# ScalarE instead of VectorE normalizes the node tiles of the dense pass, with loads, stores and shifts in another order

## The edit

The write of `HN`, one VectorE operation on 128x512, becomes eight ScalarE operations on 128x64 each, `Relu` with the row's reciprocal root as the scale. VectorE keeps the reciprocal. ScalarE's new part stands behind the roots and ahead of `node_out`, and VectorE's next subtraction into the same `xcn` buffer now waits for it. SyncE's part is reordered: a tile's store is followed by the load of the tile eight further on, half a step at a time; the source rows are loaded two steps ahead; and the stores of `HS` and `MTG` come one step earlier in its order. GpSimd adds the row to the two node tiles ahead of the source rows, where it did so behind them. A semaphore of the set-up is replaced by the one that VectorE's chained operations use.

```diff
--- before.py
+++ after.py
@@ -203,8 +203,8 @@
         s_built, s_pad, s_raw, s_wts = sems("built", "pad_written", "raw_loaded", "weights_loaded")
         s_rows, s_rowsT, s_idx, s_wcat, s_set = sems(
             "rows_ready", "rows_turned", "indices_ready", "weights_stacked", "setup_step")
-        s_oh, s_hist, s_pre, s_preT, s_dsq, s_aux = sems(
-            "onehot_ready", "onehot_counted", "rowsum_ready", "prefix_ready", "deg_root", "aux_ready")
+        s_oh, s_hist, s_pre, s_preT, s_dsq = sems(
+            "onehot_ready", "onehot_counted", "rowsum_ready", "prefix_ready", "deg_root")
         s_xl, s_xw = slots("x_loaded", 4), slots("xx_stored", 4)
         s_xcp, s_xau = sems("x_copied", "aux_copied")
         s_xd = slots("dst_gathered", len(XD_CHUNKS))
@@ -249,14 +249,14 @@
             "g1_cells", "g1_flags", "g1_turned", "g1_turned_copied", "g1_scanned", "g1_carried", "g1_result_turned",
             "g1_result_copied")
         s_nl, s_nw = slots("node_loaded", 8), slots("node_stored", 4)
-        s_n1, s_nrow, s_nnrm, s_nsq, s_nfin = sems(
-            "node_x1", "node_centred", "node_normal_step", "node_deviation", "node_final")
+        s_n1, s_hn, s_nrow, s_nnrm, s_nsq, s_nfin = sems(
+            "node_x1", "node_normalized", "node_centred", "node_normal_step", "node_deviation", "node_final")
         s_nT, s_nTS, s_hm, s_hr, s_gm, s_ot, s_oT = sems(
             "node_turned", "node_turned_copied", "hidden_sum", "hidden_out", "node_product", "node_relu", "node_rows")
         s_dg = sem("degree_step")
 
         def n_nrm_at(n, part):
-            return 3 * n + {"ssq": 1, "rstd": 2, "h": 3}[part]
+            return 2 * n + {"ssq": 1, "rstd": 2}[part]
 
 
         q_g, q_ld = slots("agg_gathered", 4), slots("dst_rows_loaded", 4)
@@ -299,13 +299,14 @@
             for n in range(NG - 2, NG + 2):
                 step(n, n % 4, n // 4 + 1)
 
-        def pairs(eng, step, lag):
+
+        def pairs(eng, step, lag, late=0):
             for n in range(8):
                 step(n, n % 4, n // 4 + 1)
-            with eng.Fori(2, NQ // 4) as q:
+            with eng.Fori(2, NQ // 4 - late) as q:
                 for j in range(4):
                     step(4 * q + j, j, q + 1)
-            for n in range(NQ - 1, NQ + lag):
+            for n in range(NQ - 1 - 4 * late, NQ + lag):
                 step(n, n % 4, n // 4 + 1)
 
 
@@ -484,35 +485,46 @@
                         return last, tiles[x][0:LASTP, :, :].rearrange("p r c -> p (r c)")
                     return slab(table, n), tiles[x][:, :, :].rearrange("p r c -> p (r c)")
 
+                def load_node(t, x):
+                    rows_dram, rows_here = rows_of(t, x, x_g, X1, x_last)
+                    sp.dma_start(rows_here, rows_dram).then_inc(s_nl[x], 16)
+
+                def load_src(n, j):
+                    need(sp, s_row, s_row_at(n - 2, "x1"))
+                    held(sp)
+                    sp.dma_start(XSL[j % 2][:, :, :].rearrange("p k c -> p (k c)"), slab(xs_g, NQ - 1 - n)).then_inc(s_xsl[j % 2], 16)
+
+
                 def step(n, j, rounds):
-                    if not outside(n, NQ):
-                        need(sp, s_row, s_row_at(n - 2, "x1"))
-                        held(sp)
-                        sp.dma_start(XSL[j % 2][:, :, :].rearrange("p k c -> p (k c)"), slab(xs_g, NQ - 1 - n)).then_inc(s_xsl[j % 2], 16)
-                        for half in range(2):
-                            t, x = tile_at(n, j, half, 0)
-                            need(sp, s_nfin, t - 7)
-                            rows_dram, rows_here = rows_of(t, x, x_g, X1, x_last)
-                            sp.dma_start(rows_here, rows_dram).then_inc(s_nl[x], 16)
-                    m, i, _ = back(n, j, rounds, 2)
-                    if not outside(m, NQ):
-                        sp.wait_ge(s_nrm, s_nrm_at(m, "hs"))
-                        for h in range(2):
-                            held(sp)
-                            sp.dma_start(slab(hss_g, NG - 2 - 2 * m + h).rearrange("p (k c) -> p k c", c=C), HS[i % 2][:, :, h, :]).then_inc(s_hw[i % 2], 16)
-                    m, i, _ = back(n, j, rounds, 4)
-                    if not outside(m, NQ):
-                        sp.wait_ge(s_mt, m + 1)
-                        for h in range(2):
-                            held(sp)
-                            sp.dma_start(slab(ag_g, NG - 2 - 2 * m + h), MTG[i % 2][:, h, :, :].rearrange("p k c -> p (k c)")).then_inc(s_aw[i % 2], 16)
-                        for half in range(2):
-                            t, x = tile_at(m, i, half, 0)
+                    for half in range(2):
+                        t, x = tile_at(n, j, half, 4)
+                        if not outside(t, ND):
                             sp.wait_ge(s_nfin, t + 1)
                             rows_dram, rows_here = rows_of(t, x % 4, out_g, OB, out_last)
                             sp.dma_start(rows_dram, rows_here).then_inc(s_nw[x % 4], 16)
-
-                pairs(sp, step, 4)
+                            t, x = tile_at(n, j, half, -4)
+                            if not outside(t, ND):
+                                load_node(t, x)
+                        if half and not outside(n + 2, NQ):
+                            load_src(n + 2, (j + 2) % 4)
+                        m, i, _ = back(n, j, rounds, 1)
+                        if not half and not outside(m, NQ):
+                            sp.wait_ge(s_nrm, s_nrm_at(m, "hs"))
+                            for h in range(2):
+                                held(sp)
+                                sp.dma_start(slab(hss_g, NG - 2 - 2 * m + h).rearrange("p (k c) -> p k c", c=C), HS[i % 2][:, :, h, :]).then_inc(s_hw[i % 2], 16)
+                        m, i, _ = back(n, j, rounds, 3)
+                        if half and not outside(m, NQ):
+                            sp.wait_ge(s_mt, m + 1)
+                            for h in range(2):
+                                held(sp)
+                                sp.dma_start(slab(ag_g, NG - 2 - 2 * m + h), MTG[i % 2][:, h, :, :].rearrange("p k c -> p (k c)")).then_inc(s_aw[i % 2], 16)
+
+                load_src(0, 0)
+                for t in range(8):
+                    load_node(t, t)
+                load_src(1, 1)
+                pairs(sp, step, 3, late=1)
                 for s in range(2):
                     sp.wait_ge(s_hw[s], 32 * last_round(s, 2, NQ))
                     sp.wait_ge(s_aw[s], 32 * last_round(s, 2, NQ))
@@ -607,12 +619,12 @@
                 for h in (1, 0):
                     for k in range(K):
                         gather(E2G[j][:, k, h, :], e2, eidx[:, NG - 2 - 2 * n + h, 1, k:k + 1], c_g[j])
-                pool.wait_ge(s_xsl[n % 2], 16 * (n // 2 + 1))
-                pool.tensor_tensor(XSL[n % 2][:, :, :], XSL[n % 2][:, :, :], bnrow[:, 1:2, :].to_broadcast([P, 2 * K, C]), ALU.add).then_inc(s_xs1, 1)
                 for half in range(2):
                     t, u = tile_at(n, j, half, 0)
                     pool.wait_ge(s_nl[u], 16 * (t // 8 + 1))
                     pool.tensor_tensor(X1[u][:, :, :], X1[u][:, :, :], bnrow[:, 1:2, :].to_broadcast([P, R, C]), ALU.add).then_inc(s_n1, 1)
+                pool.wait_ge(s_xsl[n % 2], 16 * (n // 2 + 1))
+                pool.tensor_tensor(XSL[n % 2][:, :, :], XSL[n % 2][:, :, :], bnrow[:, 1:2, :].to_broadcast([P, 2 * K, C]), ALU.add).then_inc(s_xs1, 1)
 
 
             for s in range(2):
@@ -740,6 +752,13 @@
                 act.wait_ge(s_nnrm, n_nrm_at(t, "ssq"))
                 act.activation(lnn[x % 2][:, 3, :], lnn[x % 2][:, 2, :], ACT.Sqrt, bias=eps[:, :], scale=1.0 / C).then_inc(s_nsq, 1)
 
+            def node_normal(t, x):
+                act.wait_ge(s_nnrm, n_nrm_at(t, "rstd"))
+                need(act, s_nT, t)
+                for r in range(R):
+                    last = act.activation(HN[:, r, :], xcn[x % 2][:, r, :], ACT.Relu, scale=lnn[x % 2][:, 4, r:r + 1])
+                last.then_inc(s_hn, 1)
+
             def node_turned(t, x):
                 act.wait_ge(s_nT, t + 1)
                 need(act, s_hm, 2 * t - 2)
@@ -792,6 +811,7 @@
                     node(node_root, 0)
                     if half:
                         src(src_root, 0)
+                    node(node_normal, 0)
                     node(node_out, 2)
                     node(node_turned, 0)
                     if half:
@@ -938,8 +958,7 @@
                 chain(dve.tensor_tensor(lo_f[:, j * NC:(j + 1) * NC], lo_f[:, j * NC:(j + 1) * NC], has, ALU.mult))
                 chain(dve.tensor_scalar(aux[:, :, :, j], lo[:, j, :, :], float(ZROW), None, ALU.add))
             dve.wait_ge(s_dsq, 2)
-            dve.reciprocal(aux[:, :, :, 2], aux[:, :, :, 3]).then_inc(s_aux, 1)
-            dve.wait_ge(s_aux, 1)
+            chain(dve.reciprocal(aux[:, :, :, 2], aux[:, :, :, 3]))
 
             def aux_columns(n, j, rounds):
                 if outside(n):
@@ -1266,10 +1285,6 @@
                 s = x % 2
```

(7 more changed lines are left out.)

## What the kernel has to compute

```python
h = relu(layernorm(x));  x = x + gnn(h)        # two edge convolutions (gather, MLP, segment max), two batch norms
h = relu(layernorm(x));  out = x + gcn(h)      # two graph convolutions with self loops

def layernorm(x): return (x - mean(x)) / sqrt(var(x) + 1e-5)
def gcn_conv(h, W, b):
    return segment_sum((h @ W)[src] * (dis[src] * dis[dst])[:, None], dst) + b
gcn(h) = relu(gcn_conv(relu(gcn_conv(h, W1, b1)), W2, b2))      # 64 -> 128 -> 64
```

## Where the time went without the edit

| | before |
|---|---|
| time, median of 3 | 3495.53 us |
| profiled execution, its own time | 3476.23 us |
| its span in the profile | 3474.5 us |
| VectorE busy | 2716.3 us (78%) |
| GpSimd busy | 2565.6 us (74%) |
| TensorE busy | 2181.5 us (63%) |
| ScalarE busy | 1300.5 us (37%) |

### Profiler output for the unedited kernel

The page is one execution under the profiler, slowest core; times in us unless marked ns, Lnnn a source line. Parts: engine busy times, 40 slices in busy tenths (PEclk is TensorE's granted clock), DMA queues, the critical chain, the costliest instruction groups (busy, mean ns, idle before and its releaser), DMA issues.

```text
span 3474.5 us, 49486 instructions
## 1 busy us (share of the span) xinstructions
PE 2181.5 (63%) x9074; PEld 1024.3 (29%) x9074; DVE 2716.3 (78%) x6191; ACT 1300.5 (37%) x2406; POOL 2565.6 (74%) x2508
## 2 busy tenths in 40 slices
PE   5981113666555666564666666655777778787777
PEld 1220112222222333232222222222444344344443
DVE  6998778877776777776898989997877777777775
ACT  0003443433332333332455555554433333343333
POOL 4777777777775777776887777773677777777776
PEclk9995555766666666666788888888766665756665
DMA  1116883544443545553566666664422222222221
GB/s 41 26 25 199 293 280 102 143 125 126 124 124 88 78 78 78 80 75 84 112 131 133 129 133 131 127 135 112 78 60 61 59 62 59 60 60 59 56 56 20
DMA packets 359958, 347.58 MB, mean 100 GB/s; under 512 B 163898, under 2 KB 246125, under 8 KB 359880
## 3 DMA queue, kind: packets, MB, share of 16 engines
q1 hardware_dynamic: 284614, 272.64, 25.0%
q0 software_dynamic: 75264, 74.16, 19.8%
q10 hardware_dynamic: 2, 0.00, 0.0%
HBM read 194.66 MB, written 155.75 MB: 101 GB/s over the span
## 4 chain that ended last, share of the span: by engine, by line
POOL 27%; issue 19%; DVE 12%; PE 6%; ACT 2%; DMA 1%; DVEq 1%; ACTq 0%; POOLq 0%; SPq 0%
POOL GF L557 20%; POOL out L631 7%; PE bank L1566 2%; DVE HN L1271 2%; PE bank L1558 1%; DVE lns L1237 1%; DVE xcn L1283 1%; DVE X1S L1213 1%; DVE X1S L1216 1%; ACT sqn L737 1%; ACT HTN L752 1%; DMA GF<-ag,eidx 1%; DVE lns L1229 1%; DVE OB L1278 1%; DVE lnn L1268 1%
## 5 line engine op out<-in xcount | busy, mean ns | idle before, releaser
L557 POOL DMA_INDIRECT GF<-e,eidx x784 | 780.9, 996 | 271.6 <-issue 228.2
L557 POOL DMA_INDIRECT XD<-in_x,gidx x392 | 389.9, 995 | 158.9 <-issue 125.7
L631 POOL DMA_INDIRECT out<-XD,sidx x392 | 410.9, 1048 | 129.5 <-issue 116.0
L557 POOL DMA_INDIRECT GF<-ag,eidx x392 | 380.6, 971 | 165.2 <-issue 118.6
L557 POOL DMA_INDIRECT GF<-xx,gidx x392 | 405.0, 1033 | 119.5 <-issue 118.3
L1424 PE MATMUL bank<-ohc,ohp 128*128 128x392 bf16 x784 | 197.3, 339 | 27.4 <-DVE ohc L903 21.8
L1440 PE MATMUL bank<-ident,HP 128*128 128x128 f32 x196 | 54.7, 434 | 253.7 <-DVE HP L962 253.7
L1668 PE MATMUL bank<-ident,ZD 128*65 128x128 f32 x392 | 104.8, 419 | 145.0 <-DVE ZD L1383 144.8
L1678 PE MATMUL bank<-HTD,gw 128*64 128x512 f32 x196 | 189.8, 1071 | 0.0
L1676 PE MATMUL bank<-HT,gw 128*64 128x512 f32 x196 | 189.8, 1071 | 0.0
L1558 PE MATMUL bank<-ident,HN 128*128 128x128 f32 x392 | 77.9, 331 | 158.2 <-DVE HN L1271 157.6
(11 more groups left out here) (264 smaller groups left out, 6150.9 us busy)
## 6 DMA issues: line engine op xcount, KB each, us to landing
xx<-xxt SPq DMA_DIRECT2D x98, 272.0 KB, 4.5
e<-MT SPq DMA_DIRECT2D x196, 128.0 KB, 1.8
xt<-in_x SPq DMA_DIRECT2D x97, 256.0 KB, 4.7
X<-in_x SPq DMA_DIRECT2D x97, 256.0 KB, 4.8
out<-OB SPq DMA_DIRECT2D x97, 256.0 KB
hdp<-HDT SPq DMA_DIRECT2D x49, 256.0 KB, 3.0
xs<-GF SPq DMA_DIRECT2D x49, 256.0 KB, 3.1
m1p<-M SPq DMA_DIRECT2D x49, 256.0 KB
```

Source lines behind the costliest of these rows:

```text
L557: pool.indirect_dma_start(out=dest, out_offset=None, in_=table[:, :], in_offset=bass.IndirectOffsetOnAxis(ap=index, axis=0)).then_inc(land ...
L631: pool.indirect_dma_start(out=out[:, :], out_offset=bass.IndirectOffsetOnAxis(ap=sidx[:, NG - 1 - m, k:k + 1], axis=0), in_=XD[:, NG - 1 - ...
```

## Expected

ScalarE's serial order was to bound the dense pass: 8.2 us other work, 3.0 and 1.9 to normalization, 3.5 small operations, 0.3 waits, 16.9 us a step. Losing 0.8 x 49 = 37 us gave 3530 us, range 3445 to 3600.

## On the chip

The kernel now needs 4.3% more time.

| | before | after |
|---|---|---|
| time, median of 3 | 3495.53 us | 3641.11 us (3639.27 to 3644.14) |
| ratio to before | | 1.0426, 95% interval 1.0390 to 1.0462 |
| span of the profiled execution | 3474.5 us | 3637.4 us |
| first to last write of `HN` | 783 us | 942 us |
| one step of two tiles (that divided by 97, times 2) | 16.1 us | 19.4 us |

The change made the kernel slower by 146 us. The dense pass alone grew by 159 us by its writes of `HN`, of 163 us between the two profiled executions, so the loss lies there.

The account below looks back on a forecast made before the run.

Parts of the forecast that it names:

- the direction: Sign of the change for the whole kernel: slower 0.47, faster 0.36, within half a per cent 0.17.
- that serial loop: Dense pass: square last on ScalarE, then VectorE's sums and reciprocal, then normalization, in series; 16.6 us a step before TensorE waits.
- the small operations: ScalarE, dense pass: sixteen 64-column operations a step, some 0.22 us each if neighbours overlap, 3.5 us a step.
- the reordered loads, stores and additions: Reordered transfers and GpSimd additions take waits from GpSimd, which had slack; given nothing.
- the wait for TensorE behind the normalization: ScalarE's loop, dense pass: occasional wait for TensorE's turn and first product, 0.3 us added to a step.
- The rest of the loop: ScalarE's other work, 8.2 us a step, and square to normalization, about 3.0 us in one half, 1.9 in the other.
- VectorE bounds the pass, at 93%: Dense pass before the change: VectorE bounds the 16.1 us step, busy 93%, or 15.1 us of it.
- GpSimd allows no more than to about 15.2 us: Limit on the dense pass's step: GpSimd's 12.8 us busy and eight gaps of 0.29 us between gathers.
- the freed VectorE time: Dense pass: VectorE loses two writes of HN a step, freeing 1.4 to 2.4 us.

## Review

### Why the prediction was wrong

The prediction forecast 3530 us, in 3445 to 3600, and the kernel took 3641.11 us. It had the direction, as the likeliest of three, and the mechanism: the square is the last of ScalarE's operations in a half step, so VectorE's sum and reciprocal, the eight small operations that now write `HN`, and all evictions stand in one line. The main cause of the loss of 146 us is that serial loop. It is shown by moving the square alone to an earlier place in the changed kernel, which took it from 3641 to 3403 us, with all the small operations in it. That the reordered loads, stores and additions have no part in the loss is shown by undoing them, at 3645 us, and by making them alone, at 3476 us beside 3494.

**The step that failed: the wait for TensorE behind the normalization, put at 0.3 us a step.** The wait is ScalarE's, for TensorE's turn (the transpose of `HN`) and for its first product. It measured 3.3 us a step: 65.2 us for the product and 36.2 us for the turn, in the 31 steps from 1700 to 2300 us. The 3.0 us between, times 49 steps, are 147 us, more than the miss of 111 us. When the product was put ahead of the turn on TensorE, which took its wait out of the loop, the changed kernel fell by 116 us to 3525 us. The prediction had in hand that TensorE does the turn and then the product for ScalarE, but left them as a wait that comes now and then, and gave no row for its 0.3 us. The kernel before had 16.0 us of the product's wait ahead of 82 evictions, or 0.8 us a step, while VectorE, busy for 90%, set the pace. Once ScalarE's order sets the pace, that slack is gone and each hand-over is paid in full. Part of it comes with a lower clock of TensorE: the product kept TensorE busy for 2.9 us a step in the kernel before (105.9 / 37), at a granted clock of 0.78 to 0.90, and for 4.0 us in the changed kernel (123.4 / 31), at 0.67 to 0.71. The 1.2 GHz level is 0.5 of full speed, 2.4 GHz, so both are mixtures of the two levels. No run held the clock and changed the order alone, so how much of the loss goes by way of the clock is open.

**The small operations**, sixteen a step that write `HN`, were put at 0.22 us each behind one another. Eight took 2.02 us, 0.25 us each, which adds 0.5 us a step, or about 25 us. With one operation of 0.62 us in place of the eight, without the factor, the kernel took 3454 us. So 1.4 us a tile in the loop brought 187 us in all, more than its own 137 us; the waits for TensorE halved as well. One operation by itself is 332 ns (the median), so neighbours overlap by about 91 ns: eight times 332 less 2020, divided by seven. The Trainium skill, "ScalarE: Activation LUTs", section "What ACT_TABLE_LOAD costs", gives 186 ns plus 0.833 ns an element, about 93 ns for an operand that is a pointer to a column, and an overlap of about 93 ns; that makes an estimate of 332 ns alone and 2.01 us for eight. This trace agrees, with 332 ns and 2.02 us.

**The rest of the loop**, ScalarE's other work and the time from square to normalization, was put too high, by 1.2 us a step. ScalarE's other operations without the roots take 7.4 us (63.5% of 19.4 us, less 4.0 for the small ones and 0.9 for the roots), not 8.2, and the hand-overs to VectorE with the roots 4.5 us, not 4.9. So the sum was 8.2 + 4.9 + 3.5 + 0.3 = 16.9 us and should have been 7.4 + 4.5 + 4.0 + 3.4 = 19.3 us, the last with 0.15 us for another eviction; the step measured 19.4 us. That the direction came out right owes something to luck: with 7.4 and 4.5 us for the rest, and its own 3.5 and 0.3, the prediction would have had a step of 15.7 us, shorter than the 16.1 of before, and a faster kernel. A term too high stood in for two that were too low.

**"VectorE bounds the pass, at 93%"** did not hold either. Moving the square in the kernel before, with VectorE normalizing, brought it to 3391 us, 0.9707 of its time, so the late square already cost it about 100 us. Part of the 93% was VectorE held up while an instruction was open: the step fell by 1.8 us, of which 0.9 was the open wait for the square, and 0.9 to 1.0 was busy time that disappeared with the same operations done (14.6 to 13.6 us a step). An operation on 128x8 took 1134 ns on average in the kernel before and 168 in that one; one of the long ones took 3.61 us and ended 0.04 us after GpSimd's additions beside it. Of the 49 times that it runs in the kernel before, 30 start inside one of GpSimd's additions and take 1.47 us on average, and the other 19 take 0.17 us; with the early square none starts inside one. That the square's new place moves it out of their way is how it came out here and was not planned for.

**"GpSimd allows no more than to about 15.2 us"**, the shortest step that GpSimd's own work leaves, was 0.6 to 0.9 us too high, and the right limit in kind. With the early square the step was 14.6 us with ScalarE normalizing and 14.3 with VectorE, and both times GpSimd had next to no gap but those between gathers. Of the excess 0.3 us a step lies in its two additions to `X`, which took 1422 ns each in the kernel before and 1266 in the latter. GpSimd's limit is also why the move of the normalization brings nothing once the loop is open: 3403 us with it and 3391 without. Those 12 us are the 0.2 us a step by which GpSimd's eight gathers are longer in the first, 1056 ns each against 1027; why they are is open. The prediction's worth for the freed VectorE time, as much as 2.4 us a step on the good side, could not be had.

**The reordered loads, stores and additions**, put at nothing, took 0.9944 of the time before (0.9921 to 0.9967) alone: a small gain, of which the cause is open.

### What to carry to other kernels

Before work is moved to an engine that is half idle, follow one item around its loop: from the engine's last operation of one turn, through every engine that answers it, to the same operation of the next, and price every hand-over in full, also those that are hidden now. An engine at 93% busy need not be the bound, if its instructions are long for their size: compare mean and median, and look at what a tiny operation takes. The cheapest repair is often the place of one operation, here the one whose result another engine needs first, and it may make the move itself unnecessary.

### What the runs showed of the hardware

GpSimd's additions hold up VectorE's operations. In the kernel with the early square and VectorE normalizing, GpSimd adds to two tiles from 1926.56 to 1929.06 us, and the write of `HN` that starts on VectorE inside that time takes 1.60 us, where its median is 0.693. In that kernel 52 of the 98 writes of `HN` start outside GpSimd's additions and take at most 0.693 us; the 46 that start inside one take 1.80 us on average.

```profile
1926.56 2.50 POOL L615 TENSOR_TENSOR X<-X,bnrow 128x512 f32<-128x512 f32 x2
```

```profile
1926.60 0.68 DVE L1263 TENSOR_REDUCE lnn<-sqn 128x8 f32<-128x512 f32 x1
1927.19 0.68 DVE L1229 TENSOR_REDUCE lns<-sqs 128x8 f32<-128x512 f32 x1
1927.79 0.19 DVE L1268 RECIPROCAL lnn<-lnn 128x8 f32<-128x8 f32 x1
1928.01 1.60 DVE L1271 SCALAR_TENSOR_TENSOR HN<-xcn,lnn 128x512 f32<-128x512 f32 x1
```

VectorE's three operations ahead of it, with one tile as input each, keep their time inside the same additions: 0.68, 0.68 and 0.19 us. The Trainium skill, "SBUF — State Buffer", section "SBUF: two separate sides", says that a VectorE operation with two inputs in SBUF and a GpSimd operation that reads SBUF exclude each other for a whole instruction; the trace agrees, with the 1.60 us for `HN`, which reads two tiles, and 0.19 us for the reciprocal before it, which reads one.

The granted clock of TensorE differed between kernels that do the same matrix work in the pass: 0.67 to 0.73 in the changed kernel at 60 to 65% busy, and 0.93 in five of six stretches of the kernel with VectorE normalizing and the early square, at about 62% busy. Busy share did not tell the two apart. No run separated the cause from the effect.
